# Building the tables of a masked-sum pass on two engines, with the last recurrent cell and the mask buffers rearranged around it

## What was changed

Three things change together.

1. The tables: both signs of a part go in step, through separate halves of the scratch buffers, so that an engine works on one sign while the other sign's last result is on its way. The three roundings to bf16 (`tensor_copy` on DVE) become `activation(..., Copy)` on ACT. ACT's gates of the last edge cell come after all table work instead of in the middle.
2. The last cell's turning (`turn_cells("edge", C)`) comes on PE behind unit 0 of chunk 1 instead of behind unit 3 of chunk 0, and the addition of its result on DVE in chunk 2's node steps instead of chunk 1's.
3. The masks of the first eight units go through buffers 0 to 3, each used twice (unit 4 loads when unit 0 is multiplied). Buffers 4 to 7, which wait for the cell's turning, are first used by units 12 to 15.

```diff
+        def vparts(sign):
+            half = VT // PREP_PARTS
+            return [a[:, sign * half:(sign + 1) * half] for a in vtmp]
+        def vtable(sign, part, piece):
+            return (vp, vm)[sign].rearrange("p (t v) -> p t v", v=VCOLS)[:, part * TP:(part + 1) * TP,
+                                                                        piece * KW:(piece + 1) * KW]
...
+        def mask_load(n):
+            if n < MLOADS:
+                return n % MASKS, 16 * (n // MASKS + 1)
+            b = n % MLOADS
+            return b, 16 * (n // MLOADS + (2 if b < MASKS else 0))
...
             def load_masks(n):
-                b = n % MLOADS
-                if n >= MLOADS:
+                b, _ = mask_load(n)
+                if n < MASKS:
+                    sp.wait_ge(s_mm["edge"], C * G)
+                elif n < MLOADS + MASKS:
+                    sp.wait_ge(s_mm["norm"], n - MASKS + 1)
+                elif n < 2 * MLOADS:
+                    sp.wait_ge(s_ct["edge"], C)
+                else:
                     sp.wait_ge(s_mm["norm"], n - MLOADS + 1)
-                elif b < MLOADS // 2:
-                    sp.wait_ge(s_mm["edge"], C * G)
-                else:
-                    sp.wait_ge(s_ct["edge"], C)
...
-            for i in range(2 * PREP_PARTS):
-                act.wait_ge(s_prep, PREP_HEAD + i * PREP_SIGN + 2)
-                act.activation(vtmp[1][:, 0:VT // PREP_PARTS], vtmp[1][:, 0:VT // PREP_PARTS],
-                               ACT.Exp).then_inc(s_vexp, 1)
-                if i == 1:
-                    gates("edge", C)
+            for part in range(PREP_PARTS):
+                first = PREP_HEAD + part * PREP_STEPS
+                for sign in range(2):
+                    act.wait_ge(s_prep, first + 3 + sign)
+                    _, capped, _ = vparts(sign)
+                    act.activation(capped, capped, ACT.Exp).then_inc(s_vexp, 1)
+                for piece, sign in itertools.product(range(3), range(2)):
+                    act.wait_ge(s_prep, first + 5 + 2 * piece + sign)
+                    _, _, rest = vparts(sign)
+                    act.activation(vtable(sign, part, piece), rest.rearrange("p (t v) -> p t v", v=KW),
+                                   ACT.Copy).then_inc(s_vexp, 1)
+            gates("edge", C)
             candidate("edge", C)
...
-                s.link(dve.scalar_tensor_tensor(mine[2], mine[0], LIFT, mine[1], ALU.is_le, ALU.mult))
-                s.link(dve.tensor_copy(parts[0], rest))
-                s.link(dve.tensor_tensor(rest, rest, parts[0], ALU.subtract))
-                s.link(dve.tensor_copy(parts[1], rest))
-                s.link(dve.tensor_tensor(rest, rest, parts[1], ALU.subtract))
-                s.link(dve.tensor_copy(parts[2], rest))
...
+                for sign in range(2):
+                    arg, capped, rest = vparts(sign)
+                    dve.wait_ge(s_vexp, part * PREP_ACT + 1 + sign)
+                    s.inc(dve.scalar_tensor_tensor(rest, arg, LIFT, capped, ALU.is_le, ALU.mult))
+                for piece, sign in itertools.product(range(2), range(2)):
+                    rest = vparts(sign)[2].rearrange("p (t v) -> p t v", v=KW)
+                    dve.wait_ge(s_vexp, part * PREP_ACT + 3 + 2 * piece + sign)
+                    s.inc(dve.tensor_tensor(rest, rest, vtable(sign, part, piece), ALU.subtract))
...
-                if c == 1:
+                if c == 2:
                     result("edge", C)
...
-                        pe.wait_ge(s_prep, PREP_HEAD + (g // (G // PREP_PARTS) + 1) * 2 * PREP_SIGN)
-                    pe.wait_ge(s_mload[n % MLOADS], 16 * (n // MLOADS + 1))
+                        pe.wait_ge(s_vexp, (g // (G // PREP_PARTS) + 1) * PREP_ACT)
+                    b, count = mask_load(n)
+                    pe.wait_ge(s_mload[b], count)
...
-                    if c == 0 and g == 3:
+                    if c == 1 and g == 0:
                         turn_cells("edge", C)
```

More of the change, by code:

```diff
@@ L57 @@
 NORM_STEPS, NORM_SUMS, NORM_EXP = 18, 3, 15
-PREP_HEAD, PREP_SIGN, PREP_PARTS = 9, 8, 2
+PREP_HEAD, PREP_PARTS, PREP_STEPS, PREP_ACT = 9, 2, 10, 8
 SLOW_STEPS = 2 * HEADS
@@ L225, in build @@
         vtmp = [work[:, i * VT:(i + 1) * VT] for i in range(3)]
+        KW = HEADS * WINDOWS
+        TP = T // PREP_PARTS
+        def vparts(sign):
[4 more added lines that the diff above has]
+                                                                        piece * KW:(piece + 1) * KW]
         vp = reg3[:, 0:T * VCOLS // 2].bitcast(BF16)
@@ L395, in _ @@
                 sp.wait_ge(s_stored[b], 16 * (C * G // MASKS))
-            for n in range(MLOADS // 2):
+            for n in range(MASKS):
                 load_masks(n)
@@ L420, in load_dens @@
                 spread(HEADS, c, rden).then_inc(s_dens, 16)
-            for n in range(MLOADS // 2, C * G):
+            for n in range(MASKS, C * G):
                 load_masks(n)
@@ L1173, in _ @@
             edge_nodes(C)
-            s = Steps(dve, s_prep, PREP_HEAD + 2 * PREP_PARTS * PREP_SIGN, 0)
+            s = Steps(dve, s_prep, PREP_HEAD + PREP_PARTS * PREP_STEPS, 0)
             dve.wait_ge(s_ee, C * EDGE_STEPS)
@@ L1204, in _ @@
                 dve.wait_ge(s_stored[b], 16 * (C * G // MASKS))
-            KW = HEADS * WINDOWS
             s.link(dve.memset(top[:, 16:17], 0.0))
[L1207 to L1222, removed]
-                s.link(dve.scalar_tensor_tensor(mine[2], mine[0], LIFT, mine[1], ALU.is_le, ALU.mult))
-                s.link(dve.tensor_copy(parts[0], rest))
-                s.link(dve.tensor_tensor(rest, rest, parts[0], ALU.subtract))
-                s.link(dve.tensor_copy(parts[1], rest))
-                s.link(dve.tensor_tensor(rest, rest, parts[1], ALU.subtract))
-                s.link(dve.tensor_copy(parts[2], rest))
@@ new lines, in _ @@
+            e_v = e6[:, :].rearrange("p (t h k) -> p t h k", h=2, k=HEADS)
+            for part in range(PREP_PARTS):
+                span = slice(part * TP, (part + 1) * TP)
+                first = PREP_HEAD + part * PREP_STEPS
+                for sign in range(2):
+                    arg = vparts(sign)[0].rearrange("p (t v) -> p t v", v=KW)
+                    for k in range(HEADS):
+                        last = dve.tensor_tensor(arg[:, :, k * WINDOWS:(k + 1) * WINDOWS],
+                                                 e_v[:, span, sign, k:k + 1].to_broadcast([P, TP, WINDOWS]),
+                                                 shift[:, k * WINDOWS:(k + 1) * WINDOWS].unsqueeze(1)
+                                                 .to_broadcast([P, TP, WINDOWS]), ALU.add)
+                    s.inc(last)
+                for sign in range(2):
+                    arg, capped, _ = vparts(sign)
+                    dve.wait_ge(s_prep, first + 1 + sign)
+                    s.inc(dve.tensor_scalar(capped, arg, LIFT, None, ALU.min))
+                for sign in range(2):
+                    arg, capped, rest = vparts(sign)
[5 more added lines that the diff above has]
+                    s.inc(dve.tensor_tensor(rest, rest, vtable(sign, part, piece), ALU.subtract))
@@ L1656, in _ @@
                     if c == 0 and g % (G // PREP_PARTS) == 0:
-                        pe.wait_ge(s_prep, PREP_HEAD + (g // (G // PREP_PARTS) + 1) * 2 * PREP_SIGN)
-                    pe.wait_ge(s_mload[n % MLOADS], 16 * (n // MLOADS + 1))
+                        pe.wait_ge(s_vexp, (g // (G // PREP_PARTS) + 1) * PREP_ACT)
+                    b, count = mask_load(n)
+                    pe.wait_ge(s_mload[b], count)
                     for q in range(Q):
                         t = g * Q + q
-                        for table, mask in ((vp, kept[n % MLOADS][0]), (vm, kept[n % MLOADS][1])):
+                        for table, mask in ((vp, kept[b][0]), (vm, kept[b][1])):
                             last = pe.matmul(bank[c % 2][0:VCOLS, :], table[:, t * VCOLS:(t + 1) * VCOLS],
```

## The program it belongs to

```python
def _gat_head(h, node_adj, edge_adj, W, a):
    hW = h @ W
    hp = (node_adj > 0).astype(hW.dtype) @ hW
    hm = (node_adj < 0).astype(hW.dtype) @ hW
    e_plus = leaky_relu(concatenate([hp, hm], axis=1) @ a, ALPHA)[:, 0]
    e_minus = leaky_relu(concatenate([hm, hp], axis=1) @ a, ALPHA)[:, 0]
    att = where(edge_adj > 0, e_plus[None, :], NEG_INF)
    att = where(edge_adj < 0, e_minus[None, :], att)
    att = softmax(att, axis=1)
    return att * edge_adj @ hW
...
node_support = node_adj_norm @ h
edge_output = _gru_cell(node_support, h, edge_Wih, ...)
edge_support = (_gat_head(..., gat_W[0], gat_a[0]) + _gat_head(... 1) + _gat_head(... 2)) / 3
node_output = _gru_cell(edge_support, h, node_Wih, ...)
return de[:, None] * edge_output + dn[:, None] * node_output
```

## Where the time went without the edit

| what | value |
|---|---|
| time, median of 3 runs | 2142.71 us (2137.22 to 2903.79) |
| the profiled execution's own time | 2138.43 us |
| span of the profile | 2136.6 us |
| TensorE (PE) busy | 1885.6 us, 88% |
| VectorE (DVE) busy | 1688.7 us, 79% |
| ScalarE (ACT) busy | 1457.4 us, 68% |
| L1662 PE MATMUL, the norm pass, x512 | 117.7 us, mean 390 ns; idle before it 10.7 us |
| L1700 PE MATMUL `bank<-work,reg`, out pass, x960 | 421.9 us, mean 595 ns; idle before it 17.3 us |
| norm pass, first matmul to the last one's end | 1240.8 to 1376.1 us |

### Profiler output for the unedited kernel

How to read it: one execution, slowest core, us unless ns; L and a number is a source line. 1 busy time by engine, 2 the same in 40 slices (tenths; PEclk the granted TensorE clock), 3 DMA queues, 4 the chain that set the end, 5 groups by cost and what they waited for, 6 DMA issues and landing times.

```text
span 2136.6 us, 22056 instructions
## 1 busy us (share of the span) xinstructions
PE 1885.6 (88%) x7997; PEld 1199.7 (56%) x7997; DVE 1688.7 (79%) x2514; ACT 1457.4 (68%) x1529; POOL 0.8 (0%) x7
## 2 busy tenths in 40 slices
PE   2335999699988889889999969899999999999997
PEld 1224888578878888855555536544444444444443
DVE  4668999698877989887778752498889888988985
ACT  3445666456668888888787511398878788887873
POOL 0000000000000000000000000000000000000000
PEclk9999999899999999999999979999999999999999
DMA  9999999478876766668999658532342333324220
GB/s 390 429 428 361 335 344 335 181 292 316 316 273 231 244 236 237 237 231 330 345 345 360 250 214 288 188 127 95 123 128 84 128 103 109 112 104 128 94 83 10
DMA packets 81563, 489.51 MB, mean 229 GB/s; under 512 B 8449, under 2 KB 12546, under 8 KB 36402
## 3 DMA queue, kind: packets, MB, share of 16 engines
q1 hardware_dynamic: 77138, 485.94, 61.8%
q10 hardware_dynamic: 4320, 2.20, 0.3%
HBM read 452.36 MB, written 35.75 MB: 228 GB/s over the span
## 4 chain that ended last, share of the span: by engine, by line
PE 42%; DVE 9%; ACT 1%; issue 1%; DMA 0%; DVEq 0%; ACTq 0%
PE bank L1700 25%; PE bank L1662 5%; DVE work L1347 3%; PE bank L1577 2%; DVE reg L1347 1%; PE bank L1582 1%; PE bank L1583 1%; PE bank L1584 1%; PE bank L1606 1%; PE bank L1607 1%; DVE work L1325 1%; PE bank L1682 1%; PE bank L1570 1%; PE bank L1380 1%; PE bank L1609 1%
## 5 line engine op out<-in xcount | busy, mean ns | idle before, releaser
L1700 PE MATMUL bank<-work,reg 128*128 128x512 f32 x960 | 421.9, 595 | 17.3 <-DVE ring L1296 11.4
L1347 DVE TENSOR_TENSOR work<-work,ring 128x1536 f32<-128x1536 f32 x160 | 280.4, 1753 | 68.3 <-ACT work L756 67.5
L1700 PEld LDWEIGHTS bank<-work,reg 128*128 128x128 f32 x960 | 181.6, 191 | 245.9 <-issue 219.1
L934 DVE TENSOR_TENSOR a_lo<-ring,a_hi 128x2048 fp32r<-128x2048 f32 x128 | 290.8, 2288 | 31.4 <-ACT a_hi L531 30.5
L531 ACT ACTIVATE a_hi<-ring 128x2048 fp32r<-128x2048 f32 x128 | 244.2, 1912 | 76.7 <-PE bank L1505 76.7
L1537 PE MATMUL bank<-reg,ring 128*128 128x129 f32 x2048 | 245.0, 282 | 37.0 <-DVE ring L1048 37.0
L1537 PEld LDWEIGHTS bank<-reg,ring 128*128 128x128 f32 x2048 | 238.8, 197 | 42.5 <-DVE ring L1048 32.6
L756 ACT ACTIVATE work<-work 128x1536 f32<-128x1536 f32 x160 | 235.4, 1471 | 26.1 <-DVE work L1325 26.1
L1700 PE MATMUL bank<-reg 128*128 128x512 f32 x576 | 252.7, 592 | 0.0
L1503 PE MATMUL bank<-a_hi,s_hi 128*128 128x512 f32 x512 | 207.2, 405 | 20.9 <-DVE a_lo L934 20.9
L1505 PE MATMUL bank<-a_hi,s_lo 128*128 128x512 f32 x512 | 201.7, 394 | 0.0
(11 more groups left out here) (235 smaller groups left out, 2677.3 us busy)
## 6 DMA issues: line engine op xcount, KB each, us to landing
ring<-in_adj_units SPq DMA_DIRECT2D x320, 1024.0 KB, 4.9
ring<-in_adj_rows SPq DMA_DIRECT2D x32, 2048.0 KB, 17.0
ring<-masks SPq DMA_DIRECT2D x64, 512.0 KB, 4.6
masks<-work SPq DMA_DIRECT2D x48, 512.0 KB, 9.2
masks<-ring SPq DMA_DIRECT2D x16, 512.0 KB, 9.1
reg<-lines SPq DMA_DIRECT2D x8, 768.0 KB, 10.1
ring<-lines SPq DMA_DIRECT2D x8, 768.0 KB, 7.9
out<-ring ACTq DMA_DIRECT2D x8, 256.0 KB, 2.3
```

What stands on the lines that cost most here:

```text
L934: dve.tensor_tensor(a_lo[:, ring_at(p, g)], ring[:, ring_at(p, g)], a_hi[:, (g % 4) * UNIT:(g % 4 + 1) * UNIT].bitcast(F32), ALU.subtract) ...
L1347: dve.tensor_tensor(tv, tv, spread(ring[:, ring_at("out", g, q * W, W)], HEADS, 1), ALU.mult).then_inc(s_y, 1)
L1700: last = pe.matmul(bank[1 + k][:, :], h, tiles(c * T + t)[:, k * W:(k + 1) * W], start=t == 0, stop=t == T - 1)
```

## Expected

PE was taken as nearly always busy from chunk 0's end, waiting before the sums pass only for the tables and last cell. Chunk 0's earlier end and the turning, -20.6 + 0.4 = -20 us from about 2140, gave 2120 us, range 2113 to 2127.

## Timing with the edit

Run time went down by 1.1%.

| | before | after |
|---|---|---|
| median of the runs | 2142.4 us (2137.2 to 2903.8, 4 runs) | 2116.5 us (2115.1 to 2119.5, 4 runs) |
| ratio after : before | | 0.9892, 95% interval 0.9879 to 0.9905 |
| span of the profiled execution | 2136.6 us | 2117.7 us |
| granted PE clock, whole span | 0.979 | 0.983 |

The kernel is about 1% faster. On about 2140 us the ratio is 23 us. The two spans are only 18.9 us apart: the profiled execution of the change is the slowest of its four (2119.5 us), and in it the work ahead of what the change touches ended 1.8 us later than before. The 2903.8 us run of the kernel before is an outlier and not in the ratio.

What follows compares the result with a forecast made beforehand.

Steps and rivals of the forecast that it cites:

- PE is the bound and what is won ahead of the sums pass stays won: From the end of chunk 0 at 1273.34 us to the end, PE is nearly always busy, so earlier gains should last.
- A part of the tables takes 8.4 us of DVE, the first is ready at 1236.8 us, the second at 1245.5: Tables with both signs in step: DVE 8.4 us, ACT 6.3 us; part 0 ready 9.5 us after the start, part 1 8.7 later.
- The masks of units 4 to 7 arrive in time through four buffers: Chunk 0: unit 4's load starts about 1240 us, lands after 3.4 to 4.6; each later buffer has 5.2 us for its load.
- Units 4 to 7 take 6.9 us at full clock and chunk 0 ends near 1252.7 us: End of chunk 0 on PE: units 4 to 7 take 6.9 us, ending near 1252.7 us against 1273.3 before.
- Masks 12 to 15 land before PE comes to them, so only the turning's 0.4 us is added: After chunk 0: cell finished near 1252 us, turned behind unit 8 in 0.43 us, with no PE wait for masks 12 to 15.
- The way to slower, four buffers starving the pass at a cost of 33 us: Masks 4 to 7 and 12 to 15 each take the slowest load, 9.3 us against 5.2: 2153 us; slower by over 2%: 0.02.
- The sum, -20 us and 2120 us: Whole kernel: -20.6 + 0.4 = -20 us from about 2140, so 2120 us; within 2% had chance 0.96.

## Review

### Why the prediction was right, and where it was off

**The main cause: PE, whose work sets the end from here on, no longer stands still in front of and inside the first chunk of the sums pass.** Between the copy of the last edge sums and the copy of the first chunk's sums, the stage, lay 52.69 us, now 30.93 us. PE's gap ahead of the first unit fell from 7.12 to 2.85 us, the one ahead of the fifth unit from 13.78 to 0.93 us, and in the first trace of the change the clock stayed at its upper level over both, where the same 64 matmuls take 14.2 us instead of 18.8. That last part is not sure: in a second trace of the same kernel the clock fell for a while behind a first gap of 3.13 us. There the 64 matmuls took 16.0 us with no gap among them, and the stage 31.89 us.

In the other chunks of the pass 1.0 us was given back, and the pass behind took 760.5 us in both traces, so 20.7 us arrive at the end; the two spans differ by 18.9 us, since the work ahead of the stage took 1.8 us longer in the trace of the change. The timed ratio was 0.9892 in one comparison and 0.9913 in a second one (23 and 18.6 us).

Taken apart by runs, in stage time: the new table code alone 52.69 to 43.70 us; with the four buffers for the first eight units 39.99; with the turning moved behind the ninth unit 30.93 (31.89 in the second trace). With buffers and turning as in the change, the old tables gave 42.31 us, both signs in step on DVE alone 34.36, and the roundings on ACT as well 30.93 or 31.89. The second of these steps, 3.4 or 2.5 us, is seen in the traces only: the timed ratios of the two kernels, 0.9920 and 0.9913, overlap.

Point by point:

- *PE is the bound and what is won ahead of the sums pass stays won.* Right: the out pass took 760.47 us before and 760.5 us after (763.2 in the second trace, by the scatter told below).
- *A part of the tables takes 8.4 us of DVE, the first is ready at 1236.8 us, the second at 1245.5.* The order of the steps was right, the sizes a little high: counted from the copy of the last edge sums the forecast is 16.2 and 24.9 us, and PE started on them at 15.76 and 23.78. The second part came 1.1 us sooner, because two equal DVE operations back to back take less than twice one: two caps 0.92 us, where I had put in 2 x 0.52. The rounding on ACT took 0.77 us, the guess was 0.79. By the Trainium skill ("ScalarE: Activation LUTs", "What ACT_TABLE_LOAD costs") an ACTIVATE with immediate scale and bias takes 186 ns and 0.833 ns per element, which makes an estimate of 0.75 us for 672 elements. The traces agree within 0.02 us, with 0.77 us for a rounding and 0.76 us for an exponential.
- *The masks of units 4 to 7 arrive in time through four buffers.* Right, with little to spare: PE's matmuls never stood still for one of them in the first trace, but in the second trace the first weight load of unit 7 was held for 0.54 us by a mask load. With the turning alone put back, nothing waited for masks at all.
- *Units 4 to 7 take 6.9 us at full clock and chunk 0 ends near 1252.7 us.* Right: 7.15 us, up to the copy, at a granted clock of 1.00. Counted from the last edge copy, the forecast is 32.0 us and the traces show 30.9 and 31.9. By the Trainium skill ("TensorE: Matmul & The Clock Gate", "Wait — 56ns, not 53.3ns?") matmuls of 512 columns start 215.7 ns apart at 2.4 GHz and 426.7 ns at 1.2 GHz; the trace of before agrees, with 48 of them in 10.36 us at the upper level, 215.8 ns each, and weight loads 0.43 us apart at the lower one (1241.26, 1241.69 and 1242.11 us).
- *Masks 12 to 15 land before PE comes to them, so only the turning's 0.4 us is added.* This step missed, by little: the turning added 0.4 us, and PE waited another 0.37 us for the mask of unit 12, whose load may only begin once the cell is turned. Chunks 1 to 7 took 103.82 us instead of 102.79, 1.0 us and not 0.4 us longer; the 0.2 us that are left were not followed. In the second trace PE did not wait there, and it was 0.4 us; the margin of those loads is about nothing.
- *The way to slower, four buffers starving the pass at a cost of 33 us.* It did not come about: the slowest load of the pass landed after 9.7 us, but the median stayed at 4.6 us, below the 5.2 us that three units of PE work leave, and PE lost 0.37 us to masks in all.
- *The sum, -20 us and 2120 us.* The size was right; the first comparison gave 2116.5 us, the second 2120.6 us. Part of the closeness is luck: the stage gained 21.8 us where 20.6 had been put in, the chunks behind it lost 1.0 where 0.4 had been put in, and the two errors offset each other to 20.7. Parts outside the change scatter by more than that: in seven profiles the time up to the last edge sums was 1218.8 to 1223.2 us, and the out pass 760.5 to 763.5 us. For the out pass the traces show it to be the clock at both ends. In the run with the new tables alone (763.4 us) the first 26 us had a granted clock of 0.87 instead of 0.93, and the first result was there about 1.2 us later; the final six head matmuls, on a chain with nothing beside them, took 4.55 us instead of 2.86. The second trace of the change shows the same 0.87 and 4.55 us. What makes the time up to the last edge sums scatter was not followed.

What was not tried: whether PE kept busy over the last 2.85 us gap would hold the clock in every run. The new place of ACT's gates, behind all table work, was not tried alone either; in the trace of before the gates (1236.30 to 1237.55 us) ran while ACT had 4.76 us of idle time ahead of its next exponential, so there their old place held nothing up.

### What to carry to other kernels

When a pass begins behind a serial preparation, list what the first unit really needs, and move everything else that holds PE's queue or a buffer (here a turning that nothing in the pass reads) behind the first units: it was worth 8 to 9 us here with the rest of the change in place, about as much as the new tables brought alone (9.0 us). Two independent chains of short dependent operations belong in step on one engine: the second half of the tables was ready 6.3 us sooner, and the stage 8 us shorter, before any work moved. Moving some of them to an idle engine can be worth it even where that engine is slower at it (0.77 against 0.46 us), as long as the busy one sets the pace; here the second half was ready another 3.4 us sooner. Price the parts of such a change by the wait that ends last, one after the other: here the tables took off 9.0 us, the buffers then 3.7 and the turning 8 to 9, and in another order the shares would be others: with buffers and turning in place first (10.4), the tables bring 10.4 to 11.4.

### What the runs showed of the hardware that was not expected

- The clock can fall late, even after matmuls have begun again, and the length of the gap does not settle how long it stays down. After a gap of 2.85 us PE kept a granted clock of 1.00 through the next 7 us. After 3.13 us it was 1.00 in the gap and 0.89 over the 16 us behind it; after 3.94 us, with the turning put back, it was 0.91 in the gap and 0.70 over the next 10 us, so that 32 matmuls took 10.10 us instead of 7.09. With the new tables alone the gap was 3.94 us as well, and the 32 matmuls took 8.45 us at 0.84. What decides between the two stays open.
- A cold stretch can be free: with the roundings on DVE units 0 to 3 took 9.39 us instead of 7.09, and PE still waited 0.83 us for part 1. So part of what a higher clock would have given there would have gone into that wait.
- A DVE cap or rounding of 128x672 takes 0.51 us with a dependent operation behind it, and two independent ones take 0.92 us (0.46 each). A subtraction takes 0.86 us, and two take 1.62.
